# The last tile's Gram products move ahead of five steps of the tower before the last

**Profile.** One profiled execution on the slowest core, in us unless ns is written; L12 is line 12 of the kernel. 1 busy time (PEld: TensorE's weight loads), 2 busy tenths in 40 slices (PEclk: granted clock), 3 DMA queues, 4 the chain that ended last, 5 costly groups with the idle time before them and its releaser, 6 DMA issues.

```text
span 417.3 us, 8386 instructions
## 1 busy us (share of the span) xinstructions
PE 374.9 (90%) x3232; PEld 366.7 (88%) x3232; DVE 208.6 (50%) x458; ACT 194.1 (47%) x433; POOL 287.6 (69%) x280
## 2 busy tenths in 40 slices
PE   0686999979999999999999999999999999999636
PEld 0575999979999899999999999989999999988635
DVE  1798638453438253763539252854448243822002
ACT  2353354435553555345553655345443555347414
POOL 4788758777777777777777777777777777772000
PEclk9998899999999999999999999999999999999959
DMA  8998346453436263544345353544445352423120
GB/s 206 244 251 195 91 114 147 105 137 81 108 88 149 76 131 84 118 114 90 98 97 142 82 130 78 113 118 94 106 95 128 87 119 77 104 58 68 29 44 2
DMA packets 80430, 45.87 MB, mean 110 GB/s; under 512 B 62781, under 2 KB 69301, under 8 KB 80390
## 3 DMA queue, kind: packets, MB, share of 16 engines
q1 hardware_dynamic: 64184, 16.78, 19.6%
q0 software_dynamic: 8704, 17.84, 16.9%
q10 hardware_dynamic: 7502, 10.70, 9.8%
HBM read 38.37 MB, written 6.93 MB: 109 GB/s over the span
## 4 chain that ended last, share of the span: by engine, by line
PE 76%; issue 8%; DMA 7%; POOL 4%; DVE 2%; SPq 2%; ACT 1%; ACTq 0%; POOLq 0%
PE psO L400 34%; PE psG L413 23%; PE psM L419 13%; PE psT L385 6%; DMA big<-in_tbl 5%; POOL E L369 4%; SPq L270 1%; DVE onehot L482 1%; DMA E<-in_tbl,ids_sb 1%; DVE low L468 1%; ACT high L550 1%; DMA Z<-spread_rows 0%; DMA spread_rows<-big 0%; SPq L282 0%; ACT big L591 0%
## 5 line engine op out<-in xcount | busy, mean ns | idle before, releaser
L369 POOL DMA_INDIRECT E<-in_tbl,ids_sb x272 | 286.8, 1054 | 90.3 <-issue 76.0
L400 PE MATMUL psO<-onehot,high 125*128 125x256 f32 x704 | 184.9, 297 | 20.3 <-DVE onehot L482 20.3
L482 DVE TENSOR_SCALAR onehot<-index,numberf 125x512 fp32r<-125x512 int32 x352 | 163.9, 502 | 77.9 <-PE psO L400 75.2
L400 PE MATMUL psO<-onehot,low 125*128 125x256 f32 x704 | 176.7, 285 | 0.0
L400 PEld LDWEIGHTS psO<-onehot,high 125*128 125x128 f32 x704 | 136.6, 194 | 22.4 <-DVE onehot L482 22.2
L400 PEld LDWEIGHTS psO<-onehot,low 125*128 125x128 f32 x704 | 137.1, 195 | 0.0
L413 PE MATMUL psG<-big 128*108 128x108 f32 x1024 | 105.6, 262 | 6.6 <-issue 5.5
L413 PEld LDWEIGHTS psG<-big 128*108 128x108 f32 x1024 | 102.3, 174 | 9.7 <-issue 7.7
L591 ACT COPY big<-psG 108x432 f32<-108x432 f32 x128 | 66.3, 519 | 38.2 <-PE psG L413 37.3
L563 ACT COPY big<-psT 128x384 f32<-128x384 f32 (+1 forms) x80 | 42.0, 525 | 55.1 <-PE psT L385 54.6
L419 PE MATMUL psM<-Zs,W_sb 128*128 128x256 f32 (+2 forms) x336 | 48.2, 290 | 11.8 <-issue 10.2
(11 more groups left out here) (20 smaller groups left out, 48.5 us busy)
## 6 DMA issues: line engine op xcount, KB each, us to landing
index<-in_ids_o ACTq DMA_DIRECT2D x40, 256.0 KB, 3.6
spread_rows<-big SPq DMA_DIRECT2D x62, 84.5 KB
E<-in_tbl,ids_sb POOLq DMA_INDIRECT x272, 2.6
big<-in_tbl SPq DMA_DIRECT2D x6, 448.0 KB
big<-in_tbl SPq DMA_DIRECT2D x4, 560.0 KB
Z<-spread_rows SPq DMA_DIRECT2D x16, 128.0 KB
spread_rows<-big SPq DMA_DIRECT2D x62, 21.1 KB
Z<-spread_rows SPq DMA_DIRECT2D x16, 47.5 KB
```

The costliest lines, as they stand in the source:

```text
L369: pool.indirect_dma_start(E[:, n % ER, :], None, tables[GATHERED[f]], bass.IndirectOffsetOnAxis(ap=ids_sb[:, t, f:f + 1], axis=0),).then_i ...
L400: last = pe.matmul(psO[kk % 2][:, a * UB:(a + 1) * UB], part[:, chunk, :], onehot[n % OR][:, a, :], start=(c == 0 and a == 0 and part is h ...
L482: dve.tensor_scalar(onehot[n % OR][:], index[kk % IR][0:VR, :, :], numbers[:, c:c + 1], None, ALU.is_equal).then_inc(onehot_ready, 1)
```

**Timings so far.**

| what | us |
|---|---|
| median of three runs | 420.41 |
| the profiled execution, its own time | 419.15 |
| span of its trace | 417.3 |
| PE busy in the span (90%) | 374.9 |
| tile 14's last write leaves the SP queue | 383.5 |
| tile 15's last transposes start | 384.4 |
| tile 15's burst starts, last copy out of PSUM ends | 386.3, 393.9 |
| tower of unit 7 starts on PE | 403.5 |
| the two ReLU instructions of a step, together | 0.85 |
| VectorE's part after them (0.42) ends, after the ReLUs began | 1.3 |
| one first-layer step on PE at full clock | 1.1 to 1.3 |
| last instruction of VectorE ends | 415.8 |

**Computes.**

```python
e = jnp.stack([tbl_0[ids[:, 0]], ..., tbl_26[ids[:, 26]]], axis=1)   # (2048, 27, 128)
interactions = jnp.einsum('bnd,bmd->bnm', e, e)
i, j = jnp.triu_indices(27, k=1)
z = interactions[:, i, j]                                            # (2048, 351)
h = jnp.concatenate([z, dense_ctx], axis=1)                          # (2048, 367)
h = jnp.maximum(h @ W_top1 + b_top1, 0.0)                            # 512 wide
h = jnp.maximum(h @ W_top2 + b_top2, 0.0)                            # 256 wide
y = h @ W_top3                                                       # (2048, 1)
```

**Modification.** PLAN's end is ordered anew. The burst of tile 15 comes after two steps of unit 6's tower, and the other five come after that burst and its write. The transposes of tile 15 are spread over the first two tower steps, the last group behind both. The last tile's products go to a buffer of their own (the transposed rows of tile 13, which are no longer read), so that they need not wait for tile 14's writes. Tile 14's read is issued by SyncE after tile 15's write, and its split comes after five of the seven tower steps have been issued. The split Z of unit 7 goes into the four one-hot buffers, which the last O steps have left, so that it need not wait for unit 6's tower to end.

```diff
@@ -142,8 +142,12 @@
                             (0.3, 0.31, [("R", 2 * i - 1)]), (0.9, 0.91, [("S", 2 * i - 2)]))
         last = TILES - 1
         steps += gs_split(last - 1)
-        steps += spread((0.0, 1.0, ms(UNITS - 2)), (0.05, 1.0, tr(last)), (0.3, 0.31, [("R", last - 1)]))
-        steps += [("S", last - 1)] + gs(last) + [("R", last), ("S", last)] + ms(UNITS - 1)
+
+
+        tower = ms(UNITS - 2)
+        steps += spread((0.0, 1.0, tower[:2]), (0.0, 0.9, tr(last)[:-1])) + tr(last)[-1:]
+        steps += gs(last) + [("R", last - 1), ("R", last)]
+        steps += spread((0.0, 1.0, tower[2:]), (0.7, 0.71, [("S", last - 1)])) + [("S", last)] + ms(UNITS - 1)
         return steps
 
     PLAN = plan()
@@ -164,13 +168,16 @@
         numberf = [sb(f"numberf{c}", [VR, c]) for c in kinds]
         high = sb("high", [VR, sum(chunks), D], F32R)
         low = sb("low", [VR, sum(chunks), D], F32R)
-        onehot = [sb(f"onehot{n}", [VR, 2, UB], F32R) for n in range(OR)]
+        onehot = [sb(f"onehot{n}", [P, 2, UB], F32R) for n in range(OR)]
         E = sb("E", [P, ER, D])
 
         big = sb("big", [P, (ET_BUFS + 1) * QUADS * GW])
         ET = [big[:, n * QUADS * GW:(n + 1) * QUADS * GW].rearrange("d (n f g) -> d n f g", f=F, g=QUAD)
               for n in range(ET_BUFS)]
         Gs = big[0:GW, ET_BUFS * QUADS * GW:].rearrange("p (x n) -> p x n", n=QUADS)
+
+        left = (TILES - 3) % ET_BUFS
+        Gs_last = big[0:GW, left * QUADS * GW:(left + 1) * QUADS * GW].rearrange("p (x n) -> p x n", n=QUADS)
         raw0 = (ET_BUFS + 1) * QUADS * GW - RING * WIDE
         assert raw0 >= 2 * QUADS * GW
         raw = [big[0:VR, raw0 + n * WIDE:raw0 + (n + 1) * WIDE] for n in range(RING)]
@@ -259,13 +266,24 @@
             stage = w_stage[n % 2][0:rows, :]
             return stage if len(src.shape) == 2 else stage.rearrange("p (c n) -> p c n", c=C1 // 2)
 
+        def products_of(t):
+            return Gs_last if t == TILES - 1 else Gs
+
+        def z_part(i, v, c):
+
+            return Zs[v][:, c, :] if i < UNITS - 1 else onehot[2 * v + c // 2][:, c % 2, :]
+
+        def z_part_of(i, v, cs):
+
+            return Zs[v][:, cs, :] if i < UNITS - 1 else onehot[2 * v + cs.start // 2][:, 0:cs.stop - cs.start, :]
+
         def diagonals_out(eng, t, g):
             for i0, i1, j0, j1, wrap in BLOCKS:
                 scratch = spread_rows[t % UT]
                 start = F * F - (j1 - 1 - i0 + wrap * F) * F - i0
                 dst = bass.AP(tensor=scratch.tensor, offset=scratch.offset + start * P + g * QUADS,
                               ap=[[(F - 1) * P, i1 - i0], [F * P, j1 - j0], [1, QUADS]])
-                src = Gs[QUAD * i0 + g:QUAD * (i1 - 1) + g + 1:QUAD, :, :]\
+                src = products_of(t)[QUAD * i0 + g:QUAD * (i1 - 1) + g + 1:QUAD, :, :]\
                     .rearrange("p (j q) n -> p j q n", q=QUAD)[:, F - j1:F - j0, QUAD - 1 - g, :]
                 eng.dma_start(dst, src).then_inc(rows_landed[t % UT], DMA)
 
@@ -397,7 +415,7 @@
                 for a in range(2):
                     chunk = first_chunk[2 * k + a] + c
                     for part in (high, low):
-                        last = pe.matmul(psO[kk % 2][:, a * UB:(a + 1) * UB], part[:, chunk, :], onehot[n % OR][:, a, :],
+                        last = pe.matmul(psO[kk % 2][:, a * UB:(a + 1) * UB], part[:, chunk, :], onehot[n % OR][0:VR, a, :],
                                          start=(c == 0 and a == 0 and part is high),
                                          stop=(c == pair_chunks[k] - 1 and part is low), skip_group_check=True)
                 last.then_inc(o_done, 1)
@@ -435,7 +453,7 @@
                     for c in range(K1):
                         n = weight_rows(c)
                         last = products(to, lambda w: W1_sb[w][0:n, c, m * P:(m + 1) * P],
-                                        lambda v: Zs[v][0:n, c, :], c == 0, c == K1 - 1)
+                                        lambda v: z_part(i, v, c)[0:n, :], c == 0, c == K1 - 1)
                 elif m < C1 + C2:
                     for c in range(C1):
                         if m == C1:
@@ -479,7 +497,7 @@
                     dve.wait_ge(index_landed[kk % IR], DMA * (kk // IR + 1))
                 wait_since(dve, o_done, n - OR + 1)
                 numbers = numberf[kinds.index(pair_chunks[k])]
-                dve.tensor_scalar(onehot[n % OR][:], index[kk % IR][0:VR, :, :], numbers[:, c:c + 1], None,
+                dve.tensor_scalar(onehot[n % OR][0:VR, :, :], index[kk % IR][0:VR, :, :], numbers[:, c:c + 1], None,
                                   ALU.is_equal).then_inc(onehot_ready, 1)
 
             def split_weights_low(n):
@@ -492,8 +510,8 @@
                 dve.wait_ge(z_high, t + 1)
                 at = slice(u * P, (u + 1) * P)
                 for cs, n in z_pieces:
-                    last = dve.tensor_tensor(Zs[1][0:n, cs, at], Z[0:n, cs, at], Zs[0][0:n, cs, at].bitcast(F32),
-                                             ALU.subtract)
+                    hi, lo = [z_part_of(t // UT, v, cs)[0:n, :, at] for v in range(2)]
+                    last = dve.tensor_tensor(lo, Z[0:n, cs, at], hi.bitcast(F32), ALU.subtract)
                 last.then_inc(z_low, 1)
 
             def hidden_low(i, m):
@@ -579,7 +597,7 @@
 
             def copy_gs(t, s):
                 act.wait_ge(g_done, GS * t + s + 1)
-                if s == 0:
+                if s == 0 and t < TILES - 1:
 
                     if t:
                         act.wait_ge(rows_landed[(t - 1) % UT], ROWS_DMA * ((t - 1) // UT + 1))
@@ -588,7 +606,7 @@
                 bank_ = psG[s % 2][0:GW, :]
                 src = bass.AP(tensor=bank_.tensor, offset=bank_.offset + GW - 1,
                               ap=[list(bank_.ap[0]), [-1, GW], [GW, GQ]])
-                act.copy(Gs[:, :, GQ * s:GQ * (s + 1)], src).then_inc(gs_copied, 1)
+                act.copy(products_of(t)[:, :, GQ * s:GQ * (s + 1)], src).then_inc(gs_copied, 1)
 
             def relu(i, m):
                 act.wait_ge(m_done, RELUS * i + m + 1)
@@ -604,11 +622,12 @@
             def split_z_high(t):
                 u, i = t % UT, t // UT
                 act.wait_ge(z_landed[u], ZD * (i + 1))
-
-                wait_since(act, y_done, i)
+                if i < UNITS - 1:
+
+                    wait_since(act, y_done, i)
                 at = slice(u * P, (u + 1) * P)
                 for cs, n in z_pieces:
-                    last = act.copy(Zs[0][0:n, cs, at], Z[0:n, cs, at])
+                    last = act.copy(z_part_of(i, 0, cs)[0:n, :, at], Z[0:n, cs, at])
                 last.then_inc(z_high, 1)
 
             for kk in range(IR):
```

**After the run.** Run time went down by 0.83%.

The changed kernel took 419.16 us and the kernel before 421.52 us in the median of 20 executions each. The changed kernel ranged from 414.97 to 426.34 us, and the ratio used here, 0.9917 with a 95% interval of 0.9893 to 0.9942, leaves out its six slow executions, those more than 1.5% above its fastest (the kernel before, 417.99 to 424.17 us, had none). That is 3.5 us faster (2.4 to 4.5), or 416.9 us against the 420.41 us of before; 416.3 us was forecast. By the medians of all 20 the gain is smaller, 2.4 us (0.6%). What made the six long is not known.

The account below looks back on a forecast made before the run. The prediction took a chain from tile 15's burst through its writes and reads to the last tower as the bound. 420.4 - 3.1 (earlier tower start) - 1.0 (clock) = 416.3 us, range 414.3 to 418.3.

Parts of the forecast that it names:

- The end is a chain, not a busy engine: Kernel's end: tile 15's burst, copies, writes, reads, split, last tower form a chain; PE idles 10.0 us before that tower.
- The last gather sets the start of the burst: Tile 15: gather starts at 377.5, lands within 3.2 us; burst starts near 381.8 instead of 386.3 us.
- the way to the other side that the forecast named: Tile 15: late gathers or queued transposes, burst only about 1 us earlier, end about 421.5 us; slower by over 0.2%: 0.04.
- The writes start 4.9 us sooner, and Z lands 4.9 us sooner: Tile 15: writes start near 389.0 instead of 393.9 us, Z lands near 397.3 instead of 402.2 us.
- ScalarE then holds the chain: After the burst: ScalarE issues until 393.3, then ReLUs and splits; last tower starts near 400.4 instead of 403.5 us.
- the four pairs of ReLUs: Moved tower steps on ScalarE: four pairs of 0.85 us, VectorE and PE between them, fourth ending near 398.0 us.
- Half of the last tower's 2.0 us of slow clock comes back: Last tower's first two steps: slow clock cost about 2.0 us; with PE busier ahead, half, 1.0 us, is regained.

Follow-up runs that it names:

- second profile: The changed kernel run once more with no edit: ratio 0.9921 to the kernel before (0.9888 to 0.9954), profile span 414.3 us.
- first profile: The changed kernel as first profiled, no further edit: its execution took 419.05 us, beside 419.15 us for the kernel before.

**Why the forecast held, and which of its terms were mis-sized.**

The time fell by 0.83% (interval 0.58 to 1.07%), 3.5 us, because the last tile's burst was put ahead of five steps of the tower before the last. The gain has two parts. First, the writes of tile 15, and with them the whole chain through DRAM to the last tower, can start sooner. Times of different runs are counted from the start of tile 14's burst, which both orders have in the same place of the list of steps. In the second profile of the changed kernel the writes start at 19.4 us, where they started at 24.9, 5.5 us sooner, and 2.3 of these reach the start of the last tower (32.3 us instead of 34.5). Second, TensorE no longer stands still for 10 us ahead of the last tower, and that tower ran at the full clock in both profiles of the changed kernel: 10.4 us instead of 12.2. Of these two profiles only the second shows the first part. In the first, with a late gather, the last tower started no sooner (34.9 us), and the tail was 1.5 us shorter by the clock alone.

With the same buffers but the old order the kernel was no faster (ratio 0.9989, interval 0.9963 to 1.0015), so the order is the cause. With the old order and 9.8 us of products that nothing reads on TensorE in the hole, the last tower started no sooner, took 10.4 us, and the kernel was 0.62% faster (0.35 to 0.88%), which shows the second part by itself.

The steps of the forecast, one by one:

- *The end is a chain, not a busy engine, and the old order leaves TensorE idle for 10 us.* Right, as the kernel before with its hole filled shows: 9.8 us of extra work delayed nothing.
- *The last gather sets the start of the burst, 4.5 us sooner than before.* Right in direction and size with a punctual gather (12.2 us after tile 14's burst instead of 17.3: 5.1 us sooner), but not as a fixed time. The forecast took the longest landing seen, 3.2 us, and this one took 2.5, hence 0.6 us sooner than forecast. Behind the gather stands TensorE's own queue of transposes and steps: with the last three gathers left out the burst started only another 0.55 us sooner. In the first profile of the changed kernel GpSimd began the last gather 1.3 us later; TensorE waited 2.1 us for it, the clock fell to 0.50, and the burst took 8.07 us, not 6.62. That is the way to the other side that the forecast named, in a milder form: the writes started 22.2 us after tile 14's burst, and the tail as a whole was 1.5 us shorter than before, where that of the second profile was 4.1 us shorter. The old order had slack there: without the last three gathers it ran as before (0.9991, interval 0.9963 to 1.0019).
- *The writes start 4.9 us sooner, and Z lands 4.9 us sooner.* 5.5 us for the writes; for Z some 5.2 us, an estimate, if the last read took the 2.2 us of before.
- *ScalarE then holds the chain: 4.3 us of issuing, four pairs of ReLUs, two splits; the last tower starts 3.1 us sooner.* The path was the right one: with ScalarE's four writes left out the last tower started another 3.5 us sooner, of which Z's earlier landing accounts for about 0.6. The size was off: 2.3 us, not 3.1. From the writes to the tower it took 12.8 us, where 11.4 was forecast and 9.6 was measured before. The mis-sized term is the four pairs of ReLUs with the tower steps between them: 4.7 us was forecast (393.3 to 398.0), 6.4 was measured, and 5.2 with ScalarE's writes left out. So 0.5 us was missing even at full clock, and 1.2 us is the clock: while ScalarE issues, TensorE runs out of tower steps and stands idle for 3.65 us, then resumes at about half clock (0.54), and the moved steps, which the chain now goes through, are the ones that are slow. The fifth and sixth step of that tower took 2.9 and 1.8 us, and 2.05 and 1.4 us where the idle stretch was gone. The forecast had reckoned TensorE only as "busier" ahead of the last tower, and priced no idle stretch ahead of the moved steps.
- *Half of the last tower's 2.0 us of slow clock comes back, 1.0 us.* 1.8 us came back in both profiles of the changed kernel. With the last three gathers left out 0.3 us came back (the tower took 11.9 us), and with ScalarE's writes left out none (12.8 us). So the forecast's half is a weight between outcomes and the size of none of them. How often each comes is not known, so whether it was a fair weight is not shown.

The errors ran against each other: 0.8 us too much for the start, 0.8 us too little for the clock. That they cancel so nearly in that profile is luck. The sum of 4.1 us is what the tail of the second profile shows, and a little more than the 3.5 us of all executions. The rest may be late gathers, slow last towers, or the part ahead of the tail: tile 14's burst began at 370.0 to 370.4 us in three of the four profiles with the new order (369.0 in the fourth), and at 369.0 to 369.6 in the four with the old one. No run tells these apart.

The granted clock was 0.50 behind the 10 us of before and 0.54 behind the wait of 3.65 us. On this the Trainium skill says under "HAM oscillation — how this bites in real kernels" (TensorE: Matmul & The Clock Gate) that a long enough wait between batches of products lets the clock drop, so that the next batch starts cold. These two rows agree. In the first profile a shorter wait of 2.1 us was followed by 0.55 us of transposes and another wait of 0.57 us, and then the burst ran at 0.50. The same page says under "What's actually happening" that the number of slow products differs from run to run of the same kernel. The nearest to it here is 4.65 and 6.17 us for the same four steps behind much the same waits, though in kernels that differ by three gathers.

What stays open: why single gathers took longer in the first profile and how often that happens, how often the last tower is slow, and what the order would be worth with ScalarE's writes on another engine (only their absence was tried).

**What to carry to other kernels.**

Where the end of a kernel is a chain through DRAM, put what starts the chain ahead of independent work, and use that work to fill the hole behind it. Then ask of every engine that serves both the chain and the filler, above all one that issues DMAs by hand, how long it is away: here 4.2 us of issuing on ScalarE kept some 2.9 us of the gain from arriving, by an estimate from two traces. Hoisting a step also eats the slack of its inputs, so a transfer that was never waited for becomes the wait, and its scatter becomes the kernel's. Value a recovered clock at an average of runs, not at the full difference.

**What the runs showed of the hardware.**

Issuing a transfer took ScalarE's own time. These pieces of the chain of waits of the changed kernel's first profile (start, duration, what) are its four writes and the ReLU behind them:

```profile
392.47 1.69 ACTq L288
394.16 0.04 issue
394.20 0.81 ACTq L288
395.00 0.03 issue
395.04 0.82 ACTq L288
395.85 0.03 issue
395.88 0.82 ACTq L288
...
396.80 0.07 ACT h L619
```

The first took twice as long as the others, 1.69 against 0.82 us. SyncE was issuing four writes of its own from the same moment, at 0.81 to 0.88 us each; why ScalarE's first took longer is not shown. No ReLU ran in the 4.3 us. The Trainium skill says under "What 'DMA-bound' means" (Perfetto Trace Analysis) that this window of the issuing engine is the making of descriptors, not the moving of data. No run here shows what the engine does in the window. What the traces show is that the data was not what was late: in the second profile Z was ready about 2 us ahead of its cast, an estimate (398.0 against 400.1 us).

The clock of an idle stretch can look full while the work behind it is slow. The stretches of the changed kernel's second profile, with the clock third from the end:

```profile
391.10:394.60 3.50, 0.00 (x0) 0.00 (x0) 0.00 (x0) 0.81 (x3) 0.00 (x0) 1.00 0.75 120
394.60:397.00 2.40, 2.31 (x11) 2.32 (x12) 0.85 (x2) 0.76 (x3) 0.00 (x0) 0.54 0.44 123
```

In the first profile the same idle stretch has a clock a little below 1.00, so there it had fallen before work came back:

```profile
394.50:397.60 3.10, 0.00 (x0) 0.00 (x0) 0.00 (x0) 0.80 (x3) 0.00 (x0) 0.96 0.74 117
```

In the 10 us of before it fell during the idle time too (0.70 on average over it). So the granted clock of an idle stretch does not tell the clock at which the next work starts; the row of that work does.
